# Update pass: three rounded products in place of one native fp32 product, and centred score columns

**Trace summary.** The page is one execution under the profiler, slowest core; times in us unless marked ns, Lnnn a source line. Parts: engine busy times, 40 slices in busy tenths (PEclk is TensorE's granted clock), DMA queues, the critical chain, the costliest instruction groups (busy, mean ns, idle before and its releaser), DMA issues. The chain is left out here.

```text
span 3731.1 us, 62920 instructions
## 1 busy us (share of the span) xinstructions
PE 3442.9 (92%) x20362; PEld 3261.3 (87%) x20362; DVE 2639.8 (71%) x5363; ACT 1614.8 (43%) x2311; POOL 1107.2 (30%) x1441
## 2 busy tenths in 40 slices
PE   7999999999999799169996999997899996999999
PEld 6998999999999555049996999997899996999998
DVE  4978888238635499348885777777788885777776
ACT  3333344222222355026664444444666664344443
POOL 6550211324531200438884222121211111221211
PEclk9999999999999899579998999999999998999999
DMA  4888999767865599326664333334344443455554
GB/s 116 282 262 279 281 294 297 249 207 247 256 215 164 161 307 306 115 96 204 220 219 156 125 123 130 124 130 144 123 146 133 142 142 126 148 188 178 188 180 145
DMA packets 358097, 704.18 MB, mean 189 GB/s; under 512 B 84581, under 2 KB 177474, under 8 KB 357930
## 3 DMA queue, kind: packets, MB, share of 16 engines
q1 hardware_dynamic: 243194, 472.36, 40.2%
q10 hardware_dynamic: 70160, 155.79, 10.9%
q0 software_dynamic: 44576, 73.90, 6.9%
HBM read 428.96 MB, written 376.82 MB: 216 GB/s over the span
## 5 line engine op out<-in xcount | busy, mean ns | idle before, releaser
L757 DVE TENSOR_TENSOR fr_lo<-fr_ins,fr_hi 128x768 fp32r<-128x768 f32 x158 | 152.0, 962 | 197.6 <-ACT fr_hi L1192 194.2
L1334 PE MATMUL fr_prod<-fr_w_hi,fr_hi 128*128 128x396 f32 x948 | 257.4, 353 | 8.7 <-DVE fr_lo L757 8.4
L1334 PE MATMUL fr_prod<-fr_wu_hi,fr_hi 128*128 128x396 f32 x948 | 253.9, 349 | 0.0
L2671 PE MATMUL c3b_prod<-next_w_hi,c3b_hi 128*128 128x384 f32 x948 | 249.2, 344 | 1.9 <-DVE c3b_lo L2488 1.9
L2671 PE MATMUL cv_prod<-next_w_hi,cv_hi 128*128 128x384 f32 x948 | 249.0, 344 | 1.9 <-DVE cv_lo L2488 1.9
L1334 PE MATMUL fr_prod<-fr_w_lo,fr_hi 128*128 128x396 f32 x948 | 249.5, 344 | 0.0
L1334 PE MATMUL fr_prod<-fr_w_hi,fr_lo 128*128 128x396 f32 x948 | 249.4, 344 | 0.0
L1334 PE MATMUL fr_prod<-fr_wu_lo,fr_hi 128*128 128x396 f32 x948 | 248.8, 344 | 0.0
L1334 PE MATMUL fr_prod<-fr_wu_hi,fr_lo 128*128 128x396 f32 x948 | 248.5, 343 | 0.0
L2671 PE MATMUL c3b_prod<-next_w_hi,c3b_lo 128*128 128x384 f32 x948 | 242.2, 337 | 0.0
L2671 PE MATMUL cv_prod<-next_w_lo,cv_hi 128*128 128x384 f32 x948 | 242.0, 337 | 0.0
(11 more groups left out here) (636 smaller groups left out, 9666.5 us busy)
## 6 DMA issues: line engine op xcount, KB each, us to landing
x<-fr_zrow SPq DMA_DIRECT2D x156, 384.0 KB
x<-up_x_o ACTq DMA_DIRECT2D x78, 396.5 KB, 3.8
h<-fr_outs SPq DMA_DIRECT2D x78, 396.0 KB, 3.7
u<-fr_outs SPq DMA_DIRECT2D x78, 396.0 KB, 2.8
up_ut<-u SPq DMA_DIRECT2D x78, 396.0 KB, 4.8
agg<-fr_zrow SPq DMA_DIRECT2D x78, 390.0 KB
turned_x<-fr_ins SPq DMA_DIRECT2D x79, 384.0 KB
fr_ins<-turned_x SPq DMA_DIRECT2D x79, 384.0 KB, 4.8
```

Source lines behind the costliest of these rows:

```text
L757: v.tensor_tensor(lo[:, s2, :, :], whole, hi[:, s2, :, :].bitcast(F32), ALU.subtract).then_inc(split_done, 1)
L1334: made = nc.tensor.matmul(prods[s2][:, bank, 0:c1 - c0], l[:, s2, s, :], w[:, s, c0:c1], start=(s == 0 and i == 0), stop=(s == KC - 1 and ...
L2671: made = nc.tensor.matmul(prods[s2][:, a, 0:HALF], l[:, s2, s, :], w[:, s, a * HALF:(a + 1) * HALF], start=(s == 0 and i == 0), stop=(s == ...
```

**Timings so far.**

| | before |
|---|---|
| median time of 3 runs | 3735.59 us (3726.63 to 3737.36) |
| the profiled execution's own time | 3732.78 us |
| its span | 3731.1 us |
| PE busy | 3442.9 us, 92% |
| VectorE (DVE) busy | 2639.8 us, 71% |
| ScalarE (ACT) busy | 1614.8 us, 43% |
| update pass, first to last product | 1261.5 to 1497.9 us |

**Task.**

```python
out2 = gat_conv(out1, ...)                       # 10000 x 192
combined = jnp.concatenate([x, out2], axis=-1)
return combined @ Wu + bu                        # L0
...
x = _layernorm(x + _L0_gnn_ref(...), axis=-1)    # (y - mean) / sqrt(var + 1e-5)
...
ft = jnp.einsum('nhd,ed->nhe', hh, W_fc)         # L1, 12 heads of 64
a1 = jnp.einsum('nhd,hd->nh', ft, attn_l)
a2 = jnp.einsum('nhd,hd->nh', ft, attn_r)
```

**Modification.** The turned tile and `w_up` are each split into a part rounded to fp32r and a remainder; three products of the parts (high-high, high-low, low-high) replace the native one. ScalarE writes the high part of the tile, VectorE the low part. When the weights are prepared, each row of the 24 score columns is lowered by its mean over the 768 columns times `v_sum`, so that the scores of a row need a multiplication by 1/deviation alone.

```diff
+            def centre(rows):
+                link(v.tensor_reduce(vx[:, 0:1], rows[:, 0:D], AX.X, ALU.add))
+                link(v.tensor_scalar(vx[:, 0:1], vx[:, 0:1], -1.0 / D, None, ALU.mult))
+                link(v.scalar_tensor_tensor(rows[:, D:CU], g["v_sum"][:, :], vx[:, 0:1], rows[:, D:CU], ALU.mult, ALU.add))
             for s in range(KC):
...
+                centre(wu[:, s, :])
...
             for c in range(2):
...
+                centre(g["w_up"][:, c, :])
...
+            for half in range(2):
+                dve.wait_ge(w_rounded, half + 1)
+                cols = slice(half * HALFC, (half + 1) * HALFC)
+                v.tensor_tensor(w_lo[:, :, cols], g["w_up"][:, :, cols], w_hi[:, :, cols].bitcast(F32), ALU.subtract).then_inc(w_split, 1)
+
+            def low(t, slot, turn):
+                s2 = slot % 2
+                dve.wait_ge(copied, t + 1)
+                v.tensor_tensor(ot_lo[:, s2, :, :].rearrange("p k c -> p (k c)"), turned_ps[:, s2, 0:2 * P],
+                                ot_hi[:, s2, :, :].rearrange("p k c -> p (k c)").bitcast(F32), ALU.subtract).then_inc(ot_split, 1)
...
-                v.tensor_scalar(part[:, s2, :], y[:, slot, D:CU], rstd[:, s2, :], None, ALU.mult).then_inc(parted, 1)
...
-                dve.wait_ge(parted, t + 1)
-                dve.wait_ge(shifted, t * 2 + 2)
-                v.scalar_tensor_tensor(x_o[:, slot, D:D + 24], g["v_sum"][:, :], shift[:, s2, :], part[:, s2, :],
-                                       ALU.mult, ALU.add).then_inc(scored, 1)
+                v.tensor_scalar(x_o[:, slot, D:D + 24], y[:, slot, D:CU], rstd[:, s2, :], None, ALU.mult).then_inc(scored, 1)
...
                     end(*b)
+                if live(t):
+                    low(t, slot, turn)
...
+            for half in range(2):
+                cols = slice(half * HALFC, (half + 1) * HALFC)
+                nc.scalar.activation(w_hi[:, :, cols], g["w_up"][:, :, cols], ACT.Copy).then_inc(w_rounded, 1)
...
-                    pe.wait_ge(copied, t - 1)
+                    pe.wait_ge(ot_split, t - 1)
...
-                pe.wait_ge(copied, t + 1)
+                pe.wait_ge(ot_split, t + 1)
...
                     for k in range(2):
-                        made = nc.tensor.matmul(prods[s2][:, half, 0:HALFC], ot[:, s2, k, :], g["w_up"][:, k, half * HALFC:(half + 1) * HALFC],
-                                                start=(k == 0), stop=(k == 1))
+                        for i, (l, w) in enumerate(((ot_hi, w_hi), (ot_hi, w_lo), (ot_lo, w_hi))):
+                            made = nc.tensor.matmul(prods[s2][:, half, 0:HALFC], l[:, s2, k, :], w[:, k, cols],
+                                                    start=k == 0 and i == 0, stop=k == 1 and i == 2)
...
+                if not at_least(t, 2):
+                    pe.wait_ge(w_split, 2)
```

More of the change, by code:

```diff
@@ L914, in _ @@
             link(v.tensor_reduce(g["v_sum"][:, :], vb[:, :, :].rearrange("p k (h f) -> p (k h) f", f=64), AX.X, ALU.add))
-            wu = pt["wu"]
+            wu, vx = pt["wu"], pt["vx"]
+            def centre(rows):
+                link(v.tensor_reduce(vx[:, 0:1], rows[:, 0:D], AX.X, ALU.add))
+                link(v.tensor_scalar(vx[:, 0:1], vx[:, 0:1], -1.0 / D, None, ALU.mult))
+                link(v.scalar_tensor_tensor(rows[:, D:CU], g["v_sum"][:, :], vx[:, 0:1], rows[:, D:CU], ALU.mult, ALU.add))
             for s in range(KC):
@@ L1504, in update_pass @@
         ut, o2 = sb("ut", [P, UNROLL, CU]), sb("o2", [P, UNROLL, 2 * P])
-        ot = sb("ot", [P, 2, 2, P])
+        ot_hi, ot_lo = sb("ot_hi", [P, 2, 2, P], F32R), sb("ot_lo", [P, 2, 2, P], F32R)
+        w_hi, w_lo = sb("w_hi", [P, 2, CU], F32R), sb("w_lo", [P, 2, CU], F32R)
         y = sb("y", [P, UNROLL, CU])
         x_o = sb("x_o", [P, UNROLL, D + 25])
-        part, scrap = sb("part", [P, 2, 24]), sb("scrap", [P, 1])
+        scrap = sb("scrap", [P, 1])
         stats, mv = sb("stats", [P, 2, 2, 6]), sb("mv", [P, 2, 2])
@@ L1519, in update_pass @@
         w_zero, w_in, mean_put = sem("w_zero"), sem("w_in"), sem("mean_put")
+        w_rounded, w_split, ot_split = sem("w_rounded"), sem("w_split"), sem("ot_split")
         padded, turned, copied, multiplied, prod_read = sem("padded"), sem("turned"), sem("copied"), sem("multiplied"), sem("prod_read")
-        halved, spread, rooted, shifted, parted, scored, polished = (
-            sem("halved"), sem("spread"), sem("rooted"), sem("shifted"), sem("parted"), sem("scored"), sem("polished"))
+        halved, spread, rooted, shifted, scored, polished = (
+            sem("halved"), sem("spread"), sem("rooted"), sem("shifted"), sem("scored"), sem("polished"))
         block = ctx.enter_context(nc.Block())
@@ L1610, in turn_back @@
                     act.wait_ge(multiplied, t - 1)
-                nc.scalar.activation(ot[:, slot % 2, :, :].rearrange("p k c -> p (k c)"), turned_ps[:, slot % 2, 0:2 * P],
+                nc.scalar.activation(ot_hi[:, slot % 2, :, :].rearrange("p k c -> p (k c)"), turned_ps[:, slot % 2, 0:2 * P],
                                      ACT.Copy).then_inc(copied, 1)
```

**Predicted.** TensorE was taken to bound the update pass at 2.98 us a tile, then VectorE at 2.98 again. Likeliest +3 us there and +1 to +4 us added once summed to about +5 us: 3740 us, range 3728 to 3753.

**After the run.** Change in run time: +0.71%.

The changed kernel takes 3759.65 us (median of 6 runs, 3757.15 to 3766.56) against 3734.18 us before (6 runs, 3726.63 to 3738.55). The ratio is 1.0071, with a 95% interval of 1.006 to 1.0081: it is slower by about 25 us.

A forecast was written before the change was run, and what follows sets the result against it.

The forecast's parts named there:

- the set-up: Work added once, splitting the weights and eight centrings in the first pass: +1 to +4 us together.
- TensorE's relief: Update pass: twelve rounded products and two transposes need 2.4 us of TensorE a tile instead of 2.98.
- The slack on VectorE: Update pass: VectorE waited 6.5 us over 74 tiles for products, 0.09 a tile, so its own sequence is about 2.89 us.
- The net of the low part and the shorter tail: VectorE, update pass: low part adds about 0.31 us, tail falls from 0.61 to 0.39; net +0.09 a tile, 2.98 again.
- The centrings: Eight centrings behind the first pass's background work, some 1.4 us each on VectorE, mostly hidden.
- Splitting the weights: Done once, ahead of the first products: about 1 us.
- The strongest way to the other side: Update pass: VectorE's waits were for late transfers or products; tile settles at transfers' 2.86 us, 9 us less, 3727 us.

**Why the prediction was wrong.**

The prediction was 3740 us, within 3728 to 3753; measured were 3759.65 us. The main cause is that VectorE's instruction order paced both stretches that the change lengthens: in the update pass the new low part of each tile (the remainder behind the rounded part of the turned tile) is added to that order, and in the first pass the eight centrings (the lowering of the score columns by their mean) are. The first, less what the shorter tail of the scores gives back, costs 15.05 us (233.43 to 248.48 us between VectorE's reading of the first product and of the last); the second costs 10.90 us (115.37 to 126.27 us from the 46th to the 61st tile). With the low part narrowed to 8 of its 256 columns, all waits kept, the kernel took 3740.83 us; with the centrings left out, 3746.28 us. The prediction had about +3 us for the update pass and +1 to +4 us for the set-up.

**TensorE's relief: the size was about right, but before the change TensorE was not at its limit.** The prediction read TensorE's 74.73 busy us of 75 as a limit of 2.98 us a tile and put the new products and transposes at 2.4 us. They take about 2.5 us: 2.27 from the first product to the transposes, and about 0.22 for these. But with native products, the centring and the shorter score tail, and no low part, TensorE ran without a gap at 2.88 us a tile, while the kernel before took 3.01 on average. The Trainium skill, "Perfetto Trace Analysis", section "Identifying the Most-Contended Engine", says that matmul busy time is no good measure of how close TensorE is to its roofline; this trace agrees, since 99.6% busy left room to go from 3.01 to 2.88 us. The prediction had VectorE take the pace over from TensorE; VectorE had set it already.

**The slack on VectorE: this step failed.** The prediction took 6.5 us of idle time in front of 74 product reads for a wait for the product, 0.09 us a tile that the low part could fill, and so put VectorE's own sequence at 2.89 us. It was 17 pieces of 0.38 us, one in each turn of a loop over four tiles, and VectorE's own order took the whole 3.01 us. (The prediction's 2.98 us a tile is one distance out of four: over a turn they are 2.97, 2.88, 2.87 and 3.30.) After the change, with TensorE idle for part of each tile, the idle pieces are still 6.5 us; with VectorE's tiles written out without a loop they are gone, and the kernel took 3739.70 us. There was no slack; by my estimate this alone is 0.09 x 79 = 7 us of the miss.

**The net of the low part and the shorter tail: the step was mis-sized.** The prediction had +0.31 us for the low part and -0.22 for the tail, +0.09 a tile. In the loop, the reciprocal, which stands behind the low part, starts 0.34 us later after its product read on average (8.79 us before and 10.16 after, summed over four tiles), and from the reciprocal to the next product read 0.14 us are saved (3.24 us and 2.68 summed): +0.20 a tile, 3.01 to 3.21. The predicted saving of 0.22 was read from one tile, in which 0.61 us lay between shift and product read; there 0.41 us are left, so about 0.20 is saved, as in two more tiles of the turn (0.53 to 0.33, 0.51 to 0.31). But in the tile with the loop turn only 0.09 is saved (0.97 to 0.88), and in all four the shift starts about 0.03 us later after the reciprocal, which the prediction did not have. In the loop the copy behind the shift now starts 0.10 to 0.20 us after it, while with the tiles written out it is 0.07 to 0.08; so some of the loop's own work, which an operation that has gone used to cover, probably comes to light there. Written out, a tile with low part takes 2.95 us, and the last tiles of before, where all is constant, took 2.85: +0.10, the predicted difference (the kernel before was not run written out). The prediction's sum holds for code without a loop and not for the loop that runs.

The Trainium skill, "Vector Engine (DVE) Microarchitecture Reference", section "Measured stream behaviour on trn2", gives VectorE's ordinary operations about 1.04 ns per column and 75 ns each. By that page my estimate for 256 columns is 0.34 us and for 8 columns 0.08. The traces have about 0.32 in the loop and 0.29 written out, and in the loop 0.08 to 0.10 for 8 columns: they agree roughly.

**The centrings: the price was right, "mostly hidden" was wrong.** The prediction had 1.4 us each and +1 to +4 us together with the splitting of the weights. One takes 1.46 us, but from tile 46 to 61 of the first pass VectorE works without slack on its background pieces and the pass follows its order, so all eight show: 10.90 us. The busy share of VectorE there, 13.78 of 15 us before, looked like room; what was left lay inside its own order, such as 0.36 us in each tile in which VectorE waits for ScalarE's root of VectorE's own result. Splitting the weights ahead of the update pass cost nothing: the first product read lags by 9.06 us after the change, and late tiles of the first pass already lag by 9.07.

**The strongest way to the other side** (a settling at the transfers' pace of 2.86 us) did not come about: VectorE's order, not the transfers, held the tile at 3.21 us, and the transfers' share fell from 0.96 to between 0.88 and 0.92.

**What to carry to other kernels.**

Before work is handed to an engine as "spare", list that engine's starts over one full turn of its loop: idle time that comes back once in each turn belongs to the loop, and an engine at 92% can already be the one that paces. Setup that stands between the tiles of an earlier pass is free only where that engine has slack in just those tiles. Whether TensorE, saturated by its busy time, is the limit can be tested by taking work off the other engine, as the run with native products and a shorter VectorE tail showed: a tile fell from 3.01 to 2.88 us before TensorE, then without a gap, set the pace.

**What the runs showed of the hardware.**

A loop over four tiles cost VectorE more than its idle time shows: the same operations on data took 3.21 us a tile in the loop and 2.95 written out with constant waits, 0.26 us a tile or about 1.0 us a turn, of which only 0.38 us stands as idle time in front of one operation. The rest is spread over the distances between the starts of short operations. How much of it is the turn itself and how much the waits with changing values was not separated.

At a granted clock of 1.00 a native fp32 product of 396 columns (two passes) held TensorE for about 0.67 us, since eight passes and the transposes behind them start 2.66 us apart, and three rounded products held it for about 0.54 us, as they start 0.18 us apart. The gain was real, and VectorE kept it from being used.
